# A new order of one batch step on all engines, and context parts split on GpSimd alone

## The diff under test

The order of a step, and where the context's parts are made.

1. On TensorE the first scores of batch b + 2 stand at the end of step b, ahead of the Gram product and the value products, instead of at the start of the next step. The transposed scores of batch b stand further up, one group after the first MLP layer, and the second and third stand with only a value projection between them. The first expert half stands ahead of the fourth scores, the second behind the second key projection. In the steps without expert work (b = 6 and 11) the first value projection takes the place ahead of the MLP.
2. VectorE, ScalarE and the queue of SyncE follow that order: VectorE takes the second maxima ahead of the division, and spreads the maxima right after they are split; ScalarE rounds the second half of the keys behind the last exponentials; keys and queries are stored ahead of the load of the next expert. The last two steps are written out.
3. The mixed part of the context (`split_mix` on VectorE) is gone. The rounding is one ScalarE instruction over both chunks, the remainder one GpSimd instruction over both, of twice the elements; the weights are laid out for that with one more ScalarE instruction in each of three weight loads. There are still five passes of the same shapes.

```diff
@@ -156,7 +155,7 @@
         ring_uses = []
         for b in range(-2, B + 1):
             project = 0 <= b + 2 < B
-            for present, batch, names in ((b in HOSTS, b, "prod0"), (project, b + 2, "xT q v0 k0 v1 k1"),
+            for present, batch, names in ((project, b + 2, "xT q"), (b in HOSTS, b, "prod0"), (project, b + 2, "v0 k0 v1 k1"),
                                           (b in HOSTS, b, "prod1"), (project, b + 2, "v2")):
                 if present:
                     ring_uses += [(name, batch) for name in names.split()]
...
-        PASSES = [(0, 0), (0, 1), (1, 0), (2, 2), (3, 3)]
+        PASSES = [(0, 0), (0, 2), (1, 0), (3, 1), (2, 3)]
...
-            nc.scalar.activation(cparts[:, 0, :], context(n, 0), ACT.Identity).then_inc(hi, 1)
-            nc.scalar.activation(cparts[:, 3, :], context(n, 1), ACT.Identity).then_inc(hi, 1)
+            nc.scalar.activation(cparts[:, 0:2, :], context(n), ACT.Identity).then_inc(hi, 1)
...
         def split_lo(pool, n, hi, lo):
 
-            pool.wait_ge(hi, 2 * n + 2)
-            nc.gpsimd.tensor_tensor(cparts[:, 1, :], context(n, 0), cparts[:, 0, :].bitcast(F32), ALU.subtract).then_inc(lo, 1)
-
-        def split_mix(dve, n, hi, mix):
-
-            dve.wait_ge(hi, 2 * n + 2)
-            nc.vector.scalar_tensor_tensor(cparts[:, 2, :], cparts[:, 3, :].bitcast(F32), negupper[:], context(n, 1), ALU.mult,
-                                           ALU.add).then_inc(mix, 1)
+            pool.wait_ge(hi, n + 1)
+            nc.gpsimd.tensor_tensor(cparts[:, 2:4, :], context(n), cparts[:, 0:2, :].bitcast(F32), ALU.subtract).then_inc(lo, 1)
...
                     sp.wait_ge(ctx_lo, b if b > 3 else 1)
-                    sp.wait_ge(ctx_mix, b if b > 3 else 1)
                     load_context(sp, b % B, ctx_loaded)
...
 
...
-            engine.tensor_tensor(wctx[0:64, 3, cols], staged[0:64, 1, :], wctx[0:64, 2, cols].bitcast(F32),
+            engine.tensor_tensor(wctx[0:64, 3, cols], staged[0:64, 1, :], wctx[0:64, 3, cols].bitcast(F32),
...
                     nc.scalar.activation(wctx[:, 0, cols], staged[:, 0, :], ACT.Identity).then_inc(wparts_ready, 1)
-                    nc.scalar.activation(wctx[:, 2, cols], staged[:, 1, :], ACT.Identity).then_inc(wparts_ready, 1)
+                    nc.scalar.activation(wctx[:, 3, cols], staged[:, 1, :], ACT.Identity).then_inc(wparts_ready, 1)
+                    nc.scalar.activation(wctx[64:128, 2, cols], staged[64:128, 1, :], ACT.Identity).then_inc(wparts_ready, 1)
...
@@ -423,6 +414,9 @@
                         next_context(b + 3)
                         load_query_stacks(b + 1)
                         load_key_stacks(b + 1)
+                    if 1 <= b < B - 2:
+                        store_queries(b + 2)
+                        store_keys(b + 2)
                     if b in HOSTS and HOSTS.index(b) + 2 < B:
                         load_experts(HOSTS.index(b) + 2)
                     if b == 1:
...
                         sp.dma_start(downs[:], downT.rearrange("(k p) n -> p k n", p=128)).then_inc(own_loaded, 16)
-                    if 1 <= b < B - 2:
-                        store_queries(b + 2)
-                        store_keys(b + 2)
...
+                    drain_oT(t)
                     if project:
+                        round_queries(b + 2)
+                    if project and b not in HOSTS:
                         drain_values(b + 2, 0)
-                        round_queries(b + 2)
-                    if b == B - 1:
-                        exponentials(b, 1)
-                        act.wait_ge(down_full, 1)
-                        nc.scalar.activation(xT2[:], bank(6, 2, S), ACT.Copy).then_inc(down_free, 1)
-                    if finish:
-                        act.wait_ge(tail_full, tail("hT", t) + 1)
-                        for k in range(4):
-                            last = nc.scalar.activation(hT[:, k, :], bank(7, 4, S)[:, k, :], ACT.Relu, bias=b1s[:, k:k + 1])
-                        last.then_inc(tail_free, 1)
-                    if b == B - 1:
-                        exponentials(b, 2)
+                    drain_hidden(t)
+                    exponentials(b, 0, 0, 1)
+                    if project and b in HOSTS:
+                        drain_values(b + 2, 0)
                     if project:
                         round_keys(b + 2, 0)
-                    if attend and b < B - 1:
-                        exponentials(b, 0)
+                    if t == B - 3:
+                        drain_tail("x2T", t, xT2[:], bank(7, 2, S))
+                    exponentials(b, 1, 0, 1)
                     if project:
                         drain_values(b + 2, 1)
                     if t == B - 3:
-                        drain_tail("x2T", t, xT2[:], bank(7, 2, S))
-                    if attend and b < B - 1:
-                        exponentials(b, 1)
-                    if t == B - 3:
                         drain_tail("down", t, hidden[:, 0, :], bank(7, NEXP, parts=S))
+                    exponentials(b, 2, 0, 1)
+                    halve_normalised(t)
+                    if t < NB:
+                        nc.scalar.activation(xown[:, t, :], xl[:, 1, :], ACT.Copy, scale=0.5).then_inc(xown_ready, 1)
                     if project:
                         round_keys(b + 2, 1)
...
                     t = b - 1
-                    if peak:
-                        maxima(b + 1, 0)
+                    maxima(b + 1, 1)
+                    divide(t)
+                    maxima(b + 1, 2)
+                    if project:
+                        bias_queries(b + 2)
                     if b in HOSTS:
                         add_product(b, 0)
-                    if finish:
-                        divide(t)
-                    if b == B - 1:
-                        dve.wait_ge(down_full, 2)
-                        nc.vector.tensor_copy(hidden[:, 1, :], bank(6, NEXP, parts=S)).then_inc(down_free, 1)
-                    if peak:
-                        maxima(b + 1, 1)
-                    if project:
-                        bias_queries(b + 2)
                     if b == B - 2:
                         add_product(b, 1)
-                    if peak:
-                        maxima(b + 1, 2)
-                        maxima(b + 1, 3)
+                    maxima(b + 1, 3)
+                    split(b + 1)
+                    spread(b + 1)
                     if project:
                         key_remainder(b + 2, 0)
-                    if peak:
-                        split(b + 1)
-                    if finish:
...
+                    first_residual(t)
...
-                    if peak:
-                        spread(b + 1)
-                    if finish:
-                        need(dve, xsum_done, t + 1)
-                        norm_apply(t, 1, ln2_rstd, xl2_ready)
-                    if b == B - 1:
-                        add_product(b, 1)
+                    need(dve, xsum_done, t + 1)
+                    norm_apply(t, 1, ln2_rstd, xl2_ready)
...
                     if project:
                         key_remainder(b + 2, 1)
-                    if finish:
-                        remainder(t)
+                    remainder(t)
                     if prepare:
                         next_apply(b + 3)
                     if b in HOSTS and b < B - 2:
                         add_product(b, 1)
-                    if prepare or b == B - 3:
-                        split_mix(dve, b + 3, ctx_hi, ctx_mix)
-                    if b < B - 1:
-                        dve.wait_ge(tail_full, tail("gram", t) + 1)
-                        if t == 0:
-                            nc.vector.tensor_copy(gram[:], bank(7, 2, D)).then_inc(tail_free, 1)
-                        else:
-                            nc.vector.tensor_tensor(gram[:], bank(7, 2, D), gram[:], ALU.add).then_inc(tail_free, 1)
+                    if b < B - 2:
+                        maxima(b + 2, 0)
+                    dve.wait_ge(tail_full, tail("gram", t) + 1)
+                    if t == 0:
+                        nc.vector.tensor_copy(gram[:], bank(7, 2, D)).then_inc(tail_free, 1)
+                    else:
+                        nc.vector.tensor_tensor(gram[:], bank(7, 2, D), gram[:], ALU.add).then_inc(tail_free, 1)
...
-                for b in STEPS:
-                    attend, peak, project, prepare, finish = stages(b)
+                scores(2, 0)
+                values(0)
...
+                for b in STEPS[:-2]:
                     t = b - 1
-
...
-                    if b == B - 1:
-                        tscores(b, 0)
-                    if peak:
-                        scores(b + 1, 0)
-                    if b == 1:
-                        values(0)
+                    project = b + 2 < B
+                    scores(b + 1, 1)
+                    if project:
+                        transpose_x(b + 2)
+                    transpose_o(t)
```

(195 more changed lines are left out.)

139 lines of the change are left out of this document (75 added, 64 removed).

## The program it belongs to

```python
q = (x @ Wq + bq); k = (y @ Wk + bk); v = (y @ Wv + bv)          # 16 heads of 16
scores = jnp.einsum('bnhd,bmhd->bhnm', q, k) * scale
attn = jax.nn.softmax(scores, axis=-1)
out = jnp.einsum('bhnm,bmhd->bnhd', attn, v).reshape(B, N, IMAGE_DIM)
h = jax.nn.relu(out @ W1 + b1)
return h @ W2 + b2
...
x = x + jnp.tanh(g_xattn[0]) * _L0_xattn_ref(_layernorm(x), ctx_768, ...)
x = x + jnp.tanh(g_ffn[0]) * _L0_ffn_ref(_layernorm(x), ...)      # q.mean and q.var over (batch, row, head)
x = x + jnp.tanh(g_xattn[1]) * _L1_xattn_ref(_layernorm(x), ctx_768, ...)
x = x + jnp.tanh(g_ffn[1]) * _L1_ffn_ref(_layernorm(x), w1, w2)   # sum over 8 linear experts' parts
```

## Baseline

| | |
|---|---|
| measured, median of 3 (range) | 442.03 us (441.15 to 442.39) |
| the profiled execution's own time, and its span | 442.48 us, 440.8 us |
| TensorE (PE) busy | 415.8 us, 94% |
| VectorE (DVE) busy | 313.6 us, 71% |
| ScalarE (ACT) busy | 216.7 us, 49% |
| GpSimd (POOL) busy | 122.9 us, 28% |
| row maxima on VectorE, L943 | 72, mean 1.491 us |
| mixed context part on VectorE, L226 | 16, mean 1.276 us |
| remainder of the context on GpSimd, L221 | 16, mean 0.961 us |
| slowest and fastest core | 440.8 and 434.9 us |

### One profiled run, no edit

One profiled execution on the slowest core, in us unless ns is written; L12 is line 12 of the kernel. 1 busy time (PEld: TensorE's weight loads), 2 busy tenths in 40 slices (PEclk: granted clock), 3 DMA queues, 4 the chain that ended last, 5 costly groups with the idle time before them and its releaser, 6 DMA issues.

```text
span 440.8 us, 10408 instructions; the slowest of 8 cores (434.9 to 440.8 us)
## 1 busy us (share of the span) xinstructions
PE 415.8 (94%) x4165; PEld 358.4 (81%) x4165; DVE 313.6 (71%) x665; ACT 216.7 (49%) x473; POOL 122.9 (28%) x206
## 2 busy tenths in 40 slices
PE   6798999999999999999999999999998999999996
PEld 6787888888888978888888878788877878977785
DVE  4589577878777787878787787778672346998432
ACT  4433445546363637546473737365443453625450
POOL 6333224314132225313142334223110210710100
PEclk9988999999999999999999999999999999999999
DMA  7499999989689899859798889939984240200000
GB/s 168 125 222 271 211 273 264 223 233 195 228 185 282 183 260 261 192 175 239 222 204 270 168 254 230 219 92 247 293 199 129 57 161 1 97 1 1 0 1 19
DMA packets 40183, 77.72 MB, mean 176 GB/s; under 512 B 4856, under 2 KB 24520, under 8 KB 40136
## 3 DMA queue, kind: packets, MB, share of 16 engines
q1 hardware_dynamic: 39304, 76.43, 67.0%
q10 hardware_dynamic: 832, 0.63, 0.6%
HBM read 58.43 MB, written 18.62 MB: 175 GB/s over the span
## 4 chain that ended last, share of the span: by engine, by line
PE 67%; DVE 17%; ACT 9%; issue 3%; DMA 2%; SPq 1%; POOL 0%; DVEq 0%; ACTq 0%
PE psum L1480 11%; PE psum L1359 9%; PE psum L1446 7%; PE psum L1591 7%; PE psum L1428 7%; PE psum L1609 6%; ACT prob L697 6%; DVE mx L943 5%; PE psum L1407 4%; PE psum L1488 2%; DMA e<-in_L_xattn_Wv 2%; PE psum L1675 2%; PE psum L1740 1%; PE psum L1720 1%; DVE marked L1202 1%
## 5 line engine op out<-in xcount | busy, mean ns | idle before, releaser
L943 DVE TENSOR_REDUCE mx<-psum 100x4 f32<-100x1444 f32 (+1 forms) x72 | 106.7, 1491 | 19.0 <-PE psum L1407 18.7
L697 ACT ACTIVATE prob<-psum 120x800 f32<-120x800 f32 (+1 forms) x96 | 75.3, 844 | 25.7 <-PE psum L1428 25.7
L1428 PE MATMUL psum<-qstack,kstack 128*122 128x200 f32 x384 | 56.4, 283 | 1.0 <-ACT prob L697 0.2
L1428 PEld LDWEIGHTS psum<-qstack,kstack 128*122 128x122 f32 x384 | 48.4, 186 | 4.9 <-ACT prob L697 3.6
L1480 PE MATMUL psum<-e 128*128 128x256 f32 x208 | 50.8, 386 | 0.8 <-issue 0.8
L1480 PEld LDWEIGHTS psum<-e 128*128 128x128 f32 x208 | 37.5, 190 | 7.1 <-issue 3.0
L1359 PE MATMUL psum<-wctx,cparts 128*122 128x256 f32 x240 | 41.5, 304 | 0.9 <-DVE cparts L226 0.7
L1446 PE MATMUL psum<-prob,v 120*32 120x100 f32 (+1 forms) x1536 | 37.1, 250 | 1.8 <-issue 1.8
L1446 PEld LDWEIGHTS psum<-prob,v 120*32 120x32 f32 (+1 forms) x1536 | 33.1, 109 | 4.6 <-issue 2.7
L543 POOL TENSOR_TENSOR qm<-qT,pairmask 128x400 f32<-128x400 f32 x16 | 13.9, 870 | 82.0 <-DVE qT L932 82.0
L1359 PE MATMUL psum<-cparts,wctx 128*128 128x362 f32 x160 | 34.8, 349 | 1.0 <-DVE kparts L924 0.9
(11 more groups left out here) (262 smaller groups left out, 746.8 us busy)
## 6 DMA issues: line engine op xcount, KB each, us to landing
kstack<-kout SPq DMA_DIRECT2D x48, 362.0 KB, 7.4
kout<-kparts SPq DMA_DIRECT2D x16, 724.0 KB, 9.3
qstack<-qout SPq DMA_DIRECT2D x48, 200.0 KB, 5.0
e<-in_w1T SPq DMA_DIRECT2D x16, 512.0 KB, 4.6
e<-in_w SPq DMA_DIRECT2D x16, 512.0 KB, 6.2
qout<-qparts SPq DMA_DIRECT2D x16, 400.0 KB, 7.9
ctx<-in_ctxT SPq DMA_DIRECT2D x15, 361.0 KB, 8.9
xs<-in_x SPq DMA_DIRECT2D x6, 200.0 KB
```

The costliest lines, as they stand in the source:

```text
L697: nc.scalar.activation(prob[0:MSIZE[mc], mc, 8 * h:8 * h + 8, :].rearrange("p (g j) s -> p g (j s)", g=2), psum[0:MSIZE[mc], 2 * h:2 * h + ...
L943: nc.vector.reduce_max(mx[:, 4 * q + 2 * c + a:4 * (q + heads):4], psum[0:S, q:q + heads, 0:M], AX.X).then_inc(quad_free, 1)
L1428: last = nc.tensor.matmul(bank(2 * h + q // 2, 4 * S, parts=MWIDE)[:, 2 * S * (q % 2):2 * S * (q % 2) + 2 * S], kstack[:, b % 2, q, h, chu ...
```

## Expected

TensorE, busy 94% of the span from about 55 to 340 us, was taken to bound the kernel. Terms of -1 (eleven steps), +2 (two steps) and -1.5 (start and tail) summed to -0.5 us: 441.5 us, range 437.0 to 446.0.

## Measured

The kernel now needs 3.2% more time.

The changed kernel takes 455.87 us (median of 4, 455.18 to 456.64) against 441.59 us (440.72 to 442.39) for the kernel before on the same chip: a ratio of 1.0323, 95% interval 1.0294 to 1.0353. It is 14.3 us slower. The forecast of 441.5 us, and its range to 446.0 us, missed it.

The account below looks back on a forecast made before the run.

Parts of the forecast that it names:

- waits are a small prize: TensorE from 60 to 340 us: its waits for the maxima on VectorE come to only 4.5 us.
- the wait for the division, at 0.4 us: In a step with both expert halves: maxima now precede the division of o, whose transpose waits about 0.4 us.
- the third transposed scores wait only 0.2 us more: In a step with both expert halves: again one small group ahead of the third transposed scores, costing 0.2 us.
- what follows them 0.1 us for a key bank: In a step with both expert halves: the last values wait 0.1 us for a key bank freed later.
- Eleven steps with expert work at -1 us together: Loop steps with both expert halves: new waits slightly below old ones, giving -1 us over 11 such steps.
- 0.7 us of new waits against 0.8 of old ones: Per step with both expert halves: the new order brings 0.7 us of waits against 0.8 us before.
- The two steps without expert work at +1 us each: Fillers lost: fourth scores wait for third maxima, last values for last key rounding; +1 us each, +2 us.
- The start and the tail at -1.5 us: Mixed parts go at the start (0.52 us), near the end (0.40 us) and between first maxima: -1.5 us.
- the doubled GpSimd subtraction off the path: GpSimd subtraction for the context remainder grows from 0.96 to about 1.9 us but stays off the path.
- The case for a faster time, 437 us: Listed waits of 4.5 us all go and new waits are filled: 437 us; chance of faster 0.40.

## Review

### Why the prediction was wrong

**The main cause.** The kernel lost 14.3 us because TensorE, busy for 94% of the time, got an order in which work that had covered waits stands elsewhere. Undoing parts of the order on the chip shows it: with the end of each step and the two steps without expert work put back, the changed kernel took 448.05 us, 7.8 us less. By the trace of the changed kernel the loss lies in the steps, in the mean of the cores: 8.2 us in ten steps with expert work, 1.3 in the first step, 0.5 in the last but one, and 5.0 in the two steps without expert work, about half of that last through a fall of TensorE's clock. What comes ahead of the steps (+1.0) and behind them (-1.2) nearly cancels. The parts of the context are a small share: made alone in the other way, in the old order, they cost 1.6 us (ratio 1.0035).

**That waits are a small prize: right.** In the steps with expert work the wait that the order was meant to hide, 0.45 us ahead of the third scores, is indeed gone (from the start of the first value projection to the next group, 1.11 to 0.66 us). It came back larger at the head of the step: with nothing but 0.5 us of scores and a transpose behind the value products, TensorE waits for ScalarE's copy (+0.18 us), for the second maxima (+0.13) and for the division behind them (+0.19 and +0.11); and the first transposed scores, now right behind the first MLP layer, wait for the fourth maxima (+0.16). I had priced only the wait for the division, at 0.4 us, and had set it against a gain; the first expert half had covered the copy before.

**That the third transposed scores wait only 0.2 us more, and what follows them 0.1 us for a key bank: wrong, and the largest miss in a step.** They took 1.24 us instead of 0.89, and the expert half behind them 1.75 instead of 1.56, as the key bank came free later; the second ones gave 0.16 back. Put back alone, the end of the step gave 0.59 us in each step with expert work, 21.03 to 20.44 us, and 3.35 us of the whole. From the start of the second to the end of the third transposed scores TensorE took 2.93 us with a key projection of 0.85 us between the two (the kernel before), 2.93 us with a value projection of 0.66 us between them (the changed kernel), and 2.93 us with nothing between them (the kernel before with the first scores moved and that key projection taken behind the third transposed scores): it waits for ScalarE's exponentials in every case, so the key projection was free where it stood and costs its whole length behind them.

**Eleven steps with expert work at -1 us together: the sign was wrong.** They cost 10 x 0.82 us and, in step 1, 1.33 us: +9.5 us. I had summed 0.7 us of new waits against 0.8 of old ones; by the starts of the groups, medians over 8 cores and ten steps, a step went from 20.33 to 21.03 us, 0.70 us of waits more and not 0.1 less: only about 0.6 us of old waits went, and 1.3 us of new ones came. The 0.12 us between this and the 0.82 us of the mean lie for the most part in steps 2 and 4.

**The two steps without expert work at +1 us each: right in kind, too small.** They went from 18.24 us to 20.7. The wait ahead of the fourth scores is there, 1.39 us in step 11 on core 2, and so is one of 0.99 us ahead of the Gram product. Where the clock did not fall such a step took 19.6 us, 1.3 more than before, so the waits were priced about right. What the sum had no term for is TensorE's clock: where it fell the step took about 21.1 us or more, and that makes the other 1.2 us of the mean. Chain of waits of the changed kernel, core 2, step 11 (start us, us, what):

```profile
268.89 1.67 DVE mx L942
270.57 0.04 issue
270.61 0.42 PE psum L1399 x4
271.03 0.90 PE psum L1352 x5
271.92 3.27 PE psum L1561 x16
```

The sixteen matmuls of the first MLP layer took 3.27 us there, and 1.76 us on the same core in step 6, where the clock did not fall:

```profile
164.92 1.67 DVE mx L942
166.59 0.04 issue
166.63 0.41 PE psum L1399 x3
167.04 0.79 PE psum L1352 x5
167.83 1.76 PE psum L1561 x16
```

The wait for the maxima is much the same in both. It is there 16 times, in two steps on eight cores, at 1.3 to 1.4 us, and the clock fell behind ten of them; what sets these ten apart was not found. The granted clock of the stretches with that wait and behind it, core 0, in the changed kernel:

```profile
265.00:270.00 5.00, 3.57 (x28) 2.82 (x27) 4.60 (x6) 1.23 (x4) 0.89 (x2) 0.91 0.89 267
270.00:275.00 5.00, 5.00 (x31) 4.84 (x31) 3.00 (x4) 2.43 (x7) 1.68 (x2) 0.75 1.06 221
```

and in the run with these two steps put back:

```profile
265.00:270.00 5.00, 4.56 (x51) 3.49 (x40) 3.98 (x5) 1.31 (x4) 0.01 (x1) 1.00 0.96 238
270.00:275.00 5.00, 4.63 (x31) 3.68 (x31) 2.71 (x5) 2.20 (x7) 2.58 (x3) 1.00 0.97 244
```

The clock had fallen from 2.4 to 1.2 GHz for a part of these stretches. (1 - clock) x time of one such fall is 1.7 us of work; each core of the changed kernel had one or two between 60 and 350 us, 2.8 us in the mean, all but one in steps 6 and 11. Before, seven of eight cores had none there and one had one at 330 us. With the two steps put back none was left, and the kernel took 453.11 us, 2.8 us less. The Trainium skill, "TensorE: Matmul & The Clock Gate", section "Terms", counts the penalty of throttled time as its length times one minus the share of the clock, which is the sum used here; the trace agrees, 3.27 against 1.76 us being 1.5 of those 1.7 us.

**The start and the tail at -1.5 us, and the doubled GpSimd subtraction off the path: wrong.** The mixed part did go, but the parts alone made the kernel 1.6 us slower, and in the changed kernel the value products of batch 0 start 0.6 us later than before. The subtraction took 1.76 us instead of 0.96, near the 1.9 estimated. It needs no wait on the path to do harm: beside it VectorE's two instructions of 16 elements, which split the maxima, took 1.52 and 1.63 us in the run with the parts alone, against 0.76 and 0.65 us at this place in the kernel before and 0.17 us where GpSimd is idle, and TensorE waited 2.15 us for the second, where the kernel before shows no wait. They lasted until the GpSimd instructions beside them were done. The Trainium skill, "SBUF — State Buffer", section "Who interferes with whom", says that a VectorE instruction with two SBUF inputs contends with a GpSimd instruction that reads SBUF, that the ports they share are an exclusive lock, and that issue order decides who blocks; the trace agrees for the subtraction, which has two such inputs: it began 0.11 us behind GpSimd's and took 1.63 us against 0.17. Of the tail, what lies behind the last step gave nothing: both kernels took the same there to 0.3 us. Step 15 became 1.3 us shorter, for which the prediction had no term.

**The case for a faster time, 437 us: it fell for a reason worth knowing.** It added up listed waits. A wait ends with the last of several things, and the third scores waited for the second maxima, which stood behind the division of o. Taking the first maxima from ahead of that division changed nothing: with only the scores moved the group still took 1.11 us.

**What stays open.** Of the 6.5 us left with both parts undone, the trace places, in the mean of the cores, 2.4 us in step 4, 1.9 in the two steps without expert work, 1.5 in nine other steps, 0.4 in step 1, 0.7 in step 14 and 1.7 ahead of the loop, where the parts alone cost 2.3 us in the mean; from step 15 on it is 1.2 us less. (These are spans of all cores, which come to 7.3 us; the measured time is that of the slowest.) The 2.4 us come for the most part from a wait within the queries for which the profile names no releaser, 1.6 to 2.8 us on four cores, and a fall of the clock behind it. The changed kernel has that wait at 1.0 and 0.8 us on two cores, with a fall on one; the kernel before has none. Its cause is open, and it hides a part of what undoing the end of the step gains. Moving the first scores alone cost 7.1 us, which is close to 6.5, but 4.6 of it lie in the two steps without expert work, behind a Gram addition that stood behind a maxima on VectorE: the two costs are not the same one. The parts of the context were not put back in the changed kernel, so their share in its loss is known only from the old order.

### What to carry to other kernels

On an engine that is busy all the time, name for each wait all that it waits for, and for each group that is moved the wait that it covered where it stood: a projection of 0.85 us between two sets of scores cost nothing there, and its whole length elsewhere. Check the few steps of a loop that lack a part of the work by themselves, since a wait of more than a microsecond there cost 1.7 us more through the clock, in 10 of 16 places. And work moved to GpSimd is not free because GpSimd is idle: short VectorE instructions beside it may take its length.

### What the runs showed of the hardware

Not expected: a fall of TensorE's granted clock behind a single wait of 1.3 to 1.4 us that followed several shorter ones, at 1.7 us of work each time, in 10 of the 16 places that had this wait in the changed kernel (in the kernel before the longest wait of these two steps is 0.88 us, and it fell in none); and two VectorE instructions on 16 elements a row that took 1.52 and 1.63 us beside GpSimd instructions, and 0.17 us without one.
